# A feed-forward pipeline in which the down product moves one slot later

## What was changed

TensorE: in a slot, between the two gate-and-up halves of tile t, it now multiplies tile t-4 by the down weights, where it transposed tile t-3 before; the transposes of tile t-3 come after the second half, where the down product of tile t-3 stood. So the down product of a tile comes one slot later than its transposes. VectorE's addition of the residual, and the store and reload of the residual, follow one slot later. ScalarE copies the transposed h after the second silu and after the absolute value of z, where it copied it before the second silu. The unrolled slots at the beginning go from 4 to 6 and one is added at the end, so the loop starts one pair later.

```diff
         def run(eng, slot):
-            for t in range(4):
+            for t in range(6):
                 slot(t, t % 2, t // 2)
-            with eng.Fori(2, pairs - 3) as i:
+            with eng.Fori(3, pairs - 3) as i:
                 for c in range(2):
                     slot(2 * i + c, c, i)
-            for t in range(2 * (pairs - 3), NTOK + 3):
+            for t in range(2 * (pairs - 3), NTOK + 4):
                 slot(t, t % 2, t // 2)
...  sync (stores and loads)
-                if tile_in(t - 3):
-                    sp.wait_ge(added, t - 2)
+                if tile_in(t - 4):
+                    sp.wait_ge(added, t - 3)
                     sp.sem_inc(dma_gate, 1)
-                    sp.dma_start(dst_tile[t - 3, :, :], x_out[:, 1 - c, :]).then_inc(stored[1 - c], 16)
-                    if tile_in(t - 1):
-                        sp.dma_start(x_res[:, 1 - c, :], src_tile[t - 1, :, :]).then_inc(res_loaded[1 - c], 16)
+                    sp.dma_start(dst_tile[t - 4, :, :], x_out[:, c, :]).then_inc(stored[c], 16)
+                    if tile_in(t - 2):
+                        sp.dma_start(x_res[:, c, :], src_tile[t - 2, :, :]).then_inc(res_loaded[c], 16)
...  vector, c == 0
-                    if tile_in(t - 3):
-                        add_down(t - 3, 1, i - 2)
+                    if tile_in(t - 4):
+                        add_down(t - 4, c, i - 2)
...  vector, c == 1
-                    if tile_in(t - 3):
-                        add_down(t - 3, 0, i - 1)
+                    if tile_in(t - 4):
+                        add_down(t - 4, c, i - 2)
...  scalar
-                if tile_in(t - 3):
-                    h_copy(t - 3)
                 if tile_in(t):
                     silu(t, 1)
                 if c == 1 and pair_in(i + 2):
                     z_abs(i + 2)
+                if tile_in(t - 3):
+                    h_copy(t - 3)
...  tensor
                 if tile_in(t):
                     gate_up(t, c, 0)
-                if tile_in(t - 3):
-                    turn_h(t - 3, 1 - c)
+                if tile_in(t - 4):
+                    down(t - 4)
                 if tile_in(t):
                     gate_up(t, c, 1)
                 if tile_in(t - 3):
-                    down(t - 3)
+                    turn_h(t - 3, 1 - c)
                 if pair_in(i + 1):
                     turn_z(i + 1, c)
```

## The program it belongs to

```python
def fp4_quant_dequant(x):
    xb = x.reshape(shape[:-1] + (shape[-1] // BLOCK, BLOCK))       # BLOCK = 16
    scale = jnp.max(jnp.abs(xb), axis=-1, keepdims=True) / 6.0
    scale = jnp.maximum(scale, jnp.float32(1e-12))
    xn = xb / scale
    idx = jnp.searchsorted(_MID, jnp.abs(xn))
    q = _GRID[idx] * jnp.sign(xn) * scale
    return q.reshape(shape)

def fp4_linear(x, w):
    return jnp.einsum('bsk,nk->bsn', fp4_quant_dequant(x), fp4_quant_dequant(w))

gate = fp4_linear(x, w_gate)          # 256 -> 704
y = fp4_linear(x, w_up)               # 256 -> 704
h = jax.nn.silu(gate) * y
return fp4_linear(h, w_down)          # 704 -> 256
...
x = x + _L0_ffn_ref(_layernorm(x, axis=-1), L0_ffn_w_gate, L0_ffn_w_up, L0_ffn_w_down)
```

## Baseline

| what | value |
| --- | --- |
| time, median of 3 runs (lowest, highest) | 4077.24 us (4076.49, 4077.66) |
| profiled execution: its own time, span | 4064.41 us, 4062.6 us |
| mean granted TensorE clock of the profiled execution | 0.964 |
| busy, share of the span: PE, DVE, ACT, POOL | 89%, 80%, 54%, 23% |
| stretch 3620 to 3820 us, in the second feed-forward: PE, DVE, ACT, POOL busy | 185.35, 157.02, 77.20, 42.61 us of 200 |
| the same stretch: granted clock | 1.00 |
| line 1355, down product, six matmuls of two passes each for a tile: count, min/median/max | 1536, 379/379/765 ns |

### Its profile

One profiled execution on the slowest core, in us unless ns is written; L12 is line 12 of the kernel. 1 busy time (PEld: TensorE's weight loads), 2 busy tenths in 40 slices (PEclk: granted clock), 3 DMA queues, 4 the chain that ended last, 5 costly groups with the idle time before them and its releaser, 6 DMA issues. The chain is left out here.

```text
span 4062.6 us, 97872 instructions
## 1 busy us (share of the span) xinstructions
PE 3628.4 (89%) x29218; PEld 2386.0 (59%) x29218; DVE 3235.7 (80%) x9034; ACT 2181.8 (54%) x4615; POOL 919.5 (23%) x955
## 2 busy tenths in 40 slices
PE   4888888888988799999599999999999998899998
PEld 2455555555555566666366666666666666566666
DVE  7788888888887687876488878888888887777786
ACT  3566665665665333333376666666666665333333
POOL 3333333333331112221111111111111110121211
PEclk8999999999999899999799999999999999899999
DMA  4445344435333111111533333333223331111111
GB/s 95 83 93 101 74 90 100 81 77 109 80 75 66 37 44 41 44 41 39 145 70 69 71 67 71 59 59 64 59 59 71 70 63 36 32 46 42 43 44 36
DMA packets 268227, 268.89 MB, mean 66 GB/s; under 512 B 23760, under 2 KB 257104, under 8 KB 267856
## 3 DMA queue, kind: packets, MB, share of 16 engines
q1 hardware_dynamic: 257616, 247.62, 28.3%
q10 hardware_dynamic: 10240, 16.79, 1.7%
HBM read 163.65 MB, written 83.89 MB: 61 GB/s over the span
## 5 line engine op out<-in xcount | busy, mean ns | idle before, releaser
L597 DVE CUSTOM_DVE_ANT_0 b_biased<-b_s_ps,b_table 128x512 f32<-128x512 f32 x1024 | 692.4, 684 | 193.9 <-PE b_s_ps L851 179.7
L745 ACT ACTIVATE b_probs<-b_t_ps 128x512 f32<-128x512 f32 x1024 | 610.3, 596 | 428.0 <-PE b_t_ps L861 428.0
L861 PE MATMUL b_t_ps<-b_flip,b_shifted 128*128 128x128 f32 x4096 | 635.7, 279 | 0.7 <-DVE b_shifted L608 0.4
L861 PEld LDWEIGHTS b_t_ps<-b_flip,b_shifted 128*128 128x128 f32 x4096 | 528.6, 144 | 119.1 <-DVE b_shifted L608 18.6
L745 ACT ACTIVATE a_probs<-a_t_ps 128x128 f32<-128x128 f32 (+3 forms) x1024 | 441.4, 436 | 259.0 <-PE a_t_ps L861 238.8
L597 DVE CUSTOM_DVE_ANT_0 a_biased<-a_s_ps,a_table 128x128 f32<-128x128 f32 (+3 forms) x1024 | 487.3, 485 | 101.5 <-PE a_s_ps L851 45.2
L861 PE MATMUL a_t_ps<-ident,a_shifted 128*128 128x128 f32 x2560 | 471.0, 283 | 99.2 <-DVE a_shifted L608 93.1
L851 PE MATMUL b_s_ps<-b_k_stack,b_q_stack 96*128 96x512 bf16 x1024 | 406.0, 397 | 75.8 <-issue 50.6
L1355 PE MATMUL f_down<-wd_t,f_h_t 128*128 128x256 f32 x1536 | 368.9, 390 | 88.6 <-ACT f_h_t L1292 88.6
L608 DVE TENSOR_SCALAR b_shifted<-b_biased,b_top 128x512 f32<-128x512 f32 x768 | 433.3, 564 | 0.0
L861 PEld LDWEIGHTS a_t_ps<-ident,a_shifted 128*128 128x128 f32 x2560 | 297.3, 142 | 220.4 <-DVE a_shifted L608 119.7
(11 more groups left out here) (162 smaller groups left out, 5627.8 us busy)
## 6 DMA issues: line engine op xcount, KB each, us to landing
qk_parts<-a_parts SPq DMA_DIRECT2D x64, 384.0 KB, 2.6
a_q_stack<-qk_parts SPq DMA_DIRECT2D x192, 128.0 KB, 4.3
a_k_stack<-qk_parts SPq DMA_DIRECT2D x192, 128.0 KB, 4.3
qk_parts<-b_parts SPq DMA_DIRECT2D x64, 384.0 KB, 2.5
b_q_stack<-qk_parts SPq DMA_DIRECT2D x192, 128.0 KB, 4.1
b_k_stack<-qk_parts SPq DMA_DIRECT2D x192, 128.0 KB, 4.6
a_swapped<-a_plain ACTq DMA_DIRECT2D x128, 128.0 KB, 2.3
a_x_in<-in_x SPq DMA_DIRECT2D x16, 512.0 KB, 4.7
```

What stands on the lines that cost most here:

```text
L597: dve.tensor_tensor_reduce(out=biased[:, n % RING, 0:keys], in0=s_ps[n % RING][:, 0:keys], in1=table[:, 0 if rotary else head, first:first ...
L745: act.activation(probs[:, u % 2, m % G, 0:keys // P, :], t_ps[m % 2][:, 0:keys].rearrange("p (k q) -> p k q", q=P), ACT.Exp, scale=-1.0 if ...
L861: ins = pe.transpose(t_ps[m % 2][:, k * P:(k + 1) * P], shifted[:, m % RING, k * P:(k + 1) * P], (ident if rotary else flip)[:, :])
```

## On the chip

The kernel now needs 0.99% more time.

| | before | changed |
| --- | --- | --- |
| median (lowest, highest; runs) | 4076.86 us (4070.27, 4077.66; 4) | 4116.11 us (4110.02, 4120.02; 4) |
| profiled execution: its own time, span | 4064.41 us, 4062.6 us | 4120.02 us, 4118.3 us |
| mean granted TensorE clock | 0.964 | 0.958 |
| attention b, first to last start of `b_biased` | 1450.1 us | 1488.6 us |
| feed-forward 1, first to last `h_q` | 560.0 us | 562.8 us |

The ratio is 1.0099, with a 95% interval of 1.0081 to 1.0116, so 33 to 47 us. The two profiled executions are further apart than the medians, 55.7 us in their spans. Of these, 38.5 us lie in attention b, whose code is the same in both kernels, and 5.7 us in the two feed-forwards.

What follows compares the result with a forecast made beforehand. The prediction took a GpSimd, ScalarE and VectorE ring of 18.25 us per pair, without a matmul, to set the pace. Steady part 0, fill and drain about 3 us saved: 4074 us, range 4066 to 4081.

Steps and rivals of the forecast that it cites:

- The feed-forward's ring without a matmul: Feed-forward pair: GpSimd's multiply and norm, ScalarE applying it, VectorE's work until h_q; 4.12 + 1.13 + 12.82 + 0.18 = 18.25 us, unchanged.
- TensorE's wait for the copy of h: Down product idles 1.33 us per pair for ScalarE's copy; removed, but in TensorE's slack, so steady-part gain 0.
- the copy behind the absolute value: ScalarE's copy of h, now after the absolute value of z; down might newly wait for it; no size given.
- Fill and drain, 3 us saved: Ends of each feed-forward, where TensorE sets the pace for a few slots: 1 to 2 us saved each, about 3 us.
- the silent one of the sum: Unstated in the prediction, which summed only feed-forward terms: 0 for the steady part and about 3 us saved at the ends.
- The slower side that the prediction named: Later copy delays down and second gate-and-up half; VectorE's product waits 0.5 us in 64 pairs, 32 us, 4109 us; slower 0.06.

## Afterwards

### Why the prediction was wrong

**The main cause.** The forecast was 4074 us, 3 us less than before; 4116.11 us were measured, 39.3 us more than before. The change lengthens the code of feed-forward 1, and so moves the loop of the untouched attention b in each engine's program. At its new place TensorE runs dry twice in each turn: about 4 us at the jump back, as before, and again for 0.9 to 1.7 us some 3 us later. In eleven of 13 turns TensorE then runs over 9 of the 12 us behind the turn's start at 1.2 GHz, where it was 5.5 to 6.1 us before, and a turn takes 95.0 us on average (95.5 in the last eight) instead of 92.2. Between the two profiled executions attention b grew from 1450.1 to 1488.6 us, by 38.5 us. The strongest test: the changed kernel with 24 and 80 semaphore increments put in front of attention b on VectorE and TensorE lost the second stops on both engines, its attention b took 1446.9 us, and the ratio to the kernel before fell from 1.0099 to 1.0026.

**The feed-forward's ring without a matmul: right.** The period of a pair was forecast to stay at 18.25 us, since it is closed by GpSimd, ScalarE and VectorE; it is 18.28 us. TensorE's wait for the copy of h went, and returned as a wait of 1.63 us, though not for the copy behind the absolute value but for the residual addition: with the down product earlier in its slot, `down_ps` is not yet read out.

**Fill and drain, 3 us saved: wrong sign, small.** The new order costs 2.8 to 2.9 us from first to last `h_q` of each feed-forward: about 1 us through the period (18.29 instead of 18.25 over 23 pairs) and 1.9 us at the drain. There TensorE sets the pace, and a whole down product now stands between the halves of gate-and-up. In the last pair but one VectorE waits 0.47, 4.43 and 0.79 us for these halves, where it waited 1.57, 2.51 and 0.17; the last pair, from `h_q` to `h_q`, takes 15.68 us in both kernels. With the new order in the second feed-forward alone the kernel took 1.0006 (0.9996 to 1.0015) of the time before.

**The step that failed** is the silent one of the sum: that all outside the feed-forward keeps its time, a term put at nothing without a reason. The prediction priced the work of the slots and left the two more unrolled slots ahead of the loop and the one behind it without a price. Their own execution is cheap. Their length is not: with the old order and only that longer code, attention b took 1468.7 us and the kernel 1.0047 (1.0028 to 1.0065) of the time. The slower side that the prediction named, a product of VectorE that waits some 0.5 us for the second gate-and-up half in each pair, did not occur: the period stayed.

**TensorE, not VectorE.** With 31 instructions more on VectorE alone, VectorE stopped 1.3 us in each turn and the kernel took 1.0005 of the time (0.9993 to 1.0017). With 153 more on TensorE alone attention b took 1471.5 us; with both, where VectorE stopped 2.3 us in each turn, it took 1471.3 us.

**Stop and clock.** In the last eight turns of the changed kernel a turn loses 3.3 us. The second stop is 1.4 us of it on average. The rest goes with some 4.5 us more at the lower clock. At half the rate they would be worth about 2.2 us, which is an estimate from above. In a single kernel, the one with 153 more on TensorE, two turns with second stops of 1.19 and 1.18 us had mean clocks of 0.60 and 0.86 in their first 12 us, so 9.6 and 3.4 us at the lower clock, and took 94.9 and 93.2 us: there 6.2 us more at the lower clock cost 1.7 us. By that price 4.5 us are 1.2 us. Stop and clock together then come to 2.6 to 3.6 us, beside the measured 3.3. So both take part, and which takes more is not shown.

On fetching, the Trainium skill, page "Runtime: NRT & Kernel Launch", section "Instruction fetch mechanics", says that an engine's instructions come in blocks of 256, that the next one is fetched while one runs, that a taken branch out of the window stalls until its block is there, and that passing a block's end is mostly hidden. By that rule the first stop is the jump's own block and the second is the end of that block, reached before the next had come. The trace agrees. The stops move with the instruction count and not with the work: one more instruction on VectorE, in the kernel with the old order and longer code, puts its stop one instruction earlier, ahead of the operation instead of behind it, and TensorE's stop falls ahead of the 65th recorded instruction behind the jump in all four kernels that have it. The profile's packets of instructions show the fetch itself: TensorE resumes 1.2 to 1.5 us after the end of a packet of 16,384 bytes on queue q8. In two turns of the kernel with both additions (31 and 153), whose packets had ended 1.6 and 1.9 us behind the turn's first matmul instead of 2.4 to 3.2, it did not stop a second time. "Mostly hidden" does not hold just after a jump here: in the changed kernel TensorE stopped 0.9 to 1.7 us in every turn.

**Open.** Why the changed kernel has the long stretch at the lower clock in eleven of 13 turns, while the three others with a second stop of TensorE (the old order with the longer code, 153 more on TensorE, and both additions; 0.8 to 0.9 us on average instead of 1.3) have over 8 us of it in five or six of theirs, was not settled; the loops of ScalarE, GpSimd and SyncE also stand elsewhere, and they were not moved alone. That their place has a part in it is not excluded. So 18.6 to 21.4 of the 38.5 us are reproduced by adding code, and the whole is taken away by adding other code.

### What to carry to other kernels

A change that adds unrolled code ahead of a long loop moves that loop, and can cost more there than in the stage that it edits. Compare the stages that were not touched first, and look for "issue" waits at a fixed place just behind the jump back; a few semaphore increments ahead of the loop, on each engine, tell whether the place is the cause, and may cure it. A stop of one microsecond on TensorE soon after the stop of the jump should be priced with the clock behind it, not by its own length alone. And where two profiled executions differ by more than the medians do, look for a stage ahead of the change that differs too: it shows how much is chance.

### What the runs showed of the hardware

- At each turn of a loop of some 92 us TensorE stood still for about 4 us. With no second stop it then ran at 1.2 GHz for 3 to 6 of the next 12 us. With a second stop of about 1 us some 3 us later it was about 3 us in some turns, 7 us in a few and 9 to 10 us in the others; the same stop (1.19 and 1.18 us) in one kernel led to 9.6 and to 3.4 us.
- TensorE's second stop ended 1.2 to 1.5 us after the end of a 16,384-byte instruction packet, in 45 stops of four kernels. Where the packet had ended 1.6 and 1.9 us behind the turn's first matmul, there was no stop.
- How long VectorE stops depends on more than its own program: it stopped 1.3 us when it alone had been moved, and 2.3 us (30.5 us in 13 turns) when TensorE had been moved too, at the same instruction. Both times it resumed 1.5 to 1.9 us after the end of a packet of q14, which came later in the second case.
- Semaphore increments on TensorE follow each other at 0.15 us: the 153 ran from 1941.4 to 1964.7 us. They added only 13.8 us, because TensorE had waited 14.8 us for a DMA at that place before; 80 of them, with 24 on VectorE, added 3.3 us. So a pad is not free, and part of it can hide in a wait.
